# Inverse root of a variance in a retention layer: ScalarE square root and VectorE reciprocal, or a power on GpSimd

## The chip, the cores and the metric

One core of a Trainium2 chip. The kernel is a two-layer decoder in one program. The time is device time in microseconds (us) of one execution, lower is better.

## The reference, cut to what matters

x is 32 sequences of 128 tokens with 256 features, ctx has the same shape. Six sublayers follow one another, each adding to x; the change is in the second, a retention layer with 16 heads of 16 features:

```python
q = einsum('bld,hde->bhle', layernorm(x), W_Q);  k, v = the same from ctx with W_K, W_V
q, k = xpos(q), xpos(k, downscale=True)               # rotation with a scale
sim = einsum('bhnd,bhsd->bhns', q, k) * decay_mask    # 128 x 128 for each head
ret = einsum('bhns,bhsd->bhnd', sim, v)
mu, var = ret.mean(-1), ret.var(-1)                   # over the 16 features of a head
ret = (ret - mu) / sqrt(var + 1e-5)
out = ret * silu(layernorm(x) @ g_w.T + g_b) @ out_w.T + out_b
x = x + out
```

The change concerns `1 / sqrt(var + 1e-5)`: one number for each token and head.

## The kernel before, in words

The stage is the function `retention`. It works in float32 with matrix products in three float16 terms: each operand is split into a high part (a float16 copy, made by ScalarE) and a low part (the difference, made by GpSimd or VectorE).

The 32 sequences go in 8 groups of 4 (`NG`, `GB`). A group has 16 units (`UNITS`): a unit is 4 heads of one sequence. For a unit n TensorE computes the scores into PSUM (`score`, L1313), VectorE multiplies by the causal mask into `sim` (`mask`, L1399), ScalarE makes the high part `simh` (`sim_high`, L1541), GpSimd or VectorE the low part `siml` (`low`, L1637 or L1405), and TensorE multiplies both with v into `pO` (`retain`, L1329). Which engine makes the low part is fixed by the unit's place in its group: `DVE_LOW = (2, 7, 12)` are VectorE's, the other 13 GpSimd's.

After 8 units, half a group (m counts the halves, 16 in all), ScalarE squares `pO` (`square`, L1547), VectorE sums the squares per head and scales them to the variance `var` (`vary`, L1410 and L1412), a tile of 128 tokens x 32 (2 sequences x 16 heads). v's weights are centred in advance, so no mean has to be taken off. Then ScalarE takes the square root (`deviate`, L1552), VectorE the reciprocal (`invert`, L1417), GpSimd multiplies the gate by it (`scale`, L1645), and VectorE multiplies the retained values by that (`gated`, L1423). The result of a whole group is transposed, split (`gated_high`, `gated_low`), projected and added to x (`add_out`, L1432).

The projections for later groups run between the units: the context's split (`context_low`, L1619), the rotations of k and q (L1383 on VectorE, `add_turned`, L1626, on GpSimd), their low parts (`low_part`, L1632), the row statistics and a power for the layer norm (`power_of_var`, L1615: `rs.ve` to the power -0.5, 4 columns). The projections of the last group end in the sixth group's units, so the last two groups have none beside them.

Every engine has its own program, one instruction after another, in the order of a common step counter t: unit n is scored at t = n, its work on the other engines has fixed lags, and so has the work for a group:

```python
def each_step(run):
    for t in range(FIRST * UNITS, LAST * UNITS + 8):
        run(t)
```

`due(t, at)` gives the group whose work is due at a distance `at`, `pair(t, first, second)` the half group. An engine that waits at one instruction holds up all that stand behind it in its program. The rings limit how far the engines can be apart: `sim` has 4 buffers (`SIMS`; `mask` of unit n waits for the low part of unit n - 4), `simh` and `siml` 5 (`RING`), the scores 2; `retain` comes 4 steps behind `score` (`LAG`).

ScalarE works from function tables. The gate uses Silu, the variance Sqrt, the rest Copy, Identity and Square. The stage loads Silu's table at its start; where the function asks for another, a load stands ahead of it.

`power` is a tile of 128 x 64 elements of -0.5, filled at the start of the program.

Of the kernel before, what the change touches and what calls it, by code (L numbers as in the profile page):

```python
# [9 lines left out]
ALU = mybir.AluOpType  # L10
ACT = mybir.ActivationFunctionType
# [3 lines left out]
P = 128  # L15
# [8 lines left out]
NH, HD = 16, 16  # L24
# [1065 lines left out]
def retention(nc, sems, X, ident, power, A, ahead):  # L1090
# [11 lines left out]
    GATES = 4  # L1102
    LAG = 4
    FIRST, LAST = -3, NG + 2
    DVE_LOW = (2, 7, 12)
    with ExitStack() as scope:
        c = Core(nc, scope, sems, "r_")
        names = "QKgVo"
# [6 lines left out]
        s = {n: c.sem(n) for n in (  # L1115
            "weights_high weights_low v_summed v_centred tables_in bias_in bias_high bias_low made "
            "rstd shifted xn turned xh xl ctx_in ctx_h ctx_l k_projected k_cos k_sin k_added kh kl "
            "q_projected q_cos q_sin q_added qh ql gate_projected gate v_projected vh vl scored masked simh low_dve low_pool "
            "retained squared var_sum var deviated inverted scaled gated gated_turned gh gl out_projected x_done").split()}
        cleared = [c.sem(f"cleared{i}") for i in range(HALVES)]  # L1120
        stored = {n: [c.sem(f"{n}_stored{i}") for i in range(2)] for n in "qk"}
        loaded = {n: [c.sem(f"{n}_loaded{i}") for i in range(HALVES)] for n in "qk"}
# [19 lines left out]
        sim = [c.sb(f"sim{i}", [P, UNIT * S]) for i in range(SIMS)]  # L1142
        simh, siml = ([c.sb(f"{n}{i}", [P, UNIT * S], f16) for i in range(RING)] for n in ("simh", "siml"))
        sq = ahead.area[:, spare + DC * GT:spare + DC * GT + 2 * D].rearrange("p (h e) -> p h e", e=HD)
        varsum, var, dev, inv = (c.sb(n, [P, 2, 2 * NH]) for n in ("varsum", "var", "dev", "inv"))
        gh, gl = (c.sb(n, [P, DC, GT], f16) for n in ("gh", "gl"))
        pA4 = pA[:, :, :].rearrange("p a (b t) -> p (a b) t", t=D)
        pB4 = pB[:, :, :].rearrange("p a (b t) -> p (a b) t", t=D)
# [12 lines left out]
        def due(t, at):  # L1161
            g = (t - at) // UNITS
            return g if (t - at) % UNITS == 0 and 0 <= g < NG else None

        def unit(t, lag):
            n = t - lag
            return n if 0 <= n < NG * UNITS else None

        def pair(t, first, second):
            for hf, at in enumerate((first, second)):  # L1170
                g = due(t, at)
                if g is not None:
                    return 2 * g + hf
            return None

        def by_dve(n):
            return n % UNITS in DVE_LOW

        def lows_dve(n):
            return n // UNITS * len(DVE_LOW) + sum(u < n % UNITS for u in DVE_LOW)  # L1180

# [6 lines left out]
        with nc.Block() as block:  # L1188
# [180 lines left out]
            def _(dve):  # L1369
# [42 lines left out]
                    dve.tensor_scalar(var[:, m % 2, :], varsum[:, m % 2, :], 1.0 / HD, LN_EPS * RET * RET, ALU.mult, ALU.add)\  # L1412
                       .then_inc(s["var"], 1)

                def invert(m):
                    dve.wait_ge(s["deviated"], m + 1)
                    dve.reciprocal(inv[:, m % 2, :], dev[:, m % 2, :]).then_inc(s["inverted"], 1)  # L1417

                def gated(m):
                    g, hf = m // 2, m % 2  # L1420
                    at = gate[g % GATES][:, 2 * hf:2 * hf + 2, :].rearrange("p b d -> p (b d)")
# [12 lines left out]
                def step(t):  # L1434
                    n = unit(t, 0)
                    if n is not None:
                        mask(n)
                    n = unit(t, 2)
                    if n is not None and by_dve(n):
                        low(n)  # L1440
                    for b, at in enumerate((-48, -47, -46, -44)):
                        g = due(t, at)
                        if g is not None:
                            rs.rows(dve, X, g, b)
                    g = due(t, -40)
                    if g is not None:
                        rs.combine(dve, g)
                    g = due(t, -38)
                    if g is not None:
                        dve.wait_ge(s["rstd"], g + 1)  # L1450
                        dve.scalar_tensor_tensor(shift[:, :], rs.mean[:, :], -1.0, rstd[:, :], ALU.mult, ALU.mult)\
                           .then_inc(s["shifted"], 1)
                    for at, n, part in ((-34, "k", "cos"), (-33, "k", "sin"), (-23, "q", "cos"), (-22, "q", "sin")):
                        g = due(t, at)
                        if g is not None:
                            rotate(n, part, g)
                    g = due(t, -27)
                    if g is not None:
                        rows_low(g)
                    g = due(t, -18)  # L1460
                    if g is not None:
                        v_low(g)
                    m = pair(t, 15, 23)
                    if m is not None:
                        vary(m)
                    m = pair(t, 16, 24)
                    if m is not None:
                        invert(m)
                    m = pair(t, 19, 27)
                    if m is not None:  # L1470
                        gated(m)
                    g = due(t, 35)
                    if g is not None:
                        gated_low(g)
                    g = due(t, 38)
                    if g is not None:
                        add_out(g)
# [20 lines left out]
            def _(act):  # L1498
# [48 lines left out]
                    act.activation(sq[:, :, :], pO[m % 2][:, :].rearrange("p (h e) -> p h e", e=HD), ACT.Square)\  # L1547
                       .then_inc(s["squared"], 1)

                def deviate(m):  # L1550
                    act.wait_ge(s["var"], m + 1)
                    act.activation(dev[:, m % 2, :], var[:, m % 2, :], ACT.Sqrt).then_inc(s["deviated"], 1)  # L1552

                def gated_high(g):
                    act.wait_ge(s["gated_turned"], DC * (g + 1))
                    if g > 0:
# [3 lines left out]
                def step(t):  # L1560
                    n = unit(t, 1)
                    if n is not None:
                        sim_high(n)
                    g = due(t, -40)
                    if g is not None:
                        context_high(g)
                    for b in range(GB):
                        g = due(t, -36 + b)
                        if g is not None:
                            norm(g, b)  # L1570
                    g = due(t, -29)
                    if g is not None:
                        high("k", g)
                    g = due(t, -28)
                    if g is not None:
                        rows_high(g)
                    g = due(t, -21)
                    if g is not None:
                        take_gate(g)
                    g = due(t, -19)  # L1580
                    if g is not None:
                        v_high(g)
                    g = due(t, -18)
                    if g is not None:
                        high("q", g)
                    m = pair(t, 14, 22)
                    if m is not None:
                        square(m)
                    m = pair(t, 16, 24)
                    if m is not None:  # L1590
                        deviate(m)
                    g = due(t, 34)
                    if g is not None:
                        gated_high(g)
# [15 lines left out]
            def _(pool):  # L1610
# [19 lines left out]
                def low_part(n, g):  # L1630
                    pool.wait_ge(s[n + "h"], g + 1)
                    pool.tensor_tensor(split[n][:, 1, :, :], turned[n][:, :, :], split[n][:, 0, :, :], ALU.subtract)\  # L1632
                        .then_inc(s[n + "l"], 1)

                def low(n):
                    pool.wait_ge(s["simh"], n + 1)
                    pool.tensor_tensor(siml[n % RING][:, :], sim[n % SIMS][:, :], simh[n % RING][:, :], ALU.subtract)\  # L1637
                        .then_inc(s["low_pool"], 1)

                def scale(m):  # L1640
                    g, hf = m // 2, m % 2
                    at = gate[g % GATES][:, 2 * hf:2 * hf + 2, :].rearrange("p b (h e) -> p (b h) e", e=HD)
                    pool.wait_ge(s["inverted"], m + 1)
                    pool.wait_ge(s["gate"], g + 1)
                    pool.tensor_tensor(at, at, spread(inv[:, m % 2, :], HD), ALU.mult).then_inc(s["scaled"], 1)  # L1645

                def step(t):
                    g = due(t, -39)
                    if g is not None:
                        power_of_var(g)  # L1650
                    n = unit(t, 1)
                    if n is not None and not by_dve(n):
                        low(n)
                    g = due(t, -38)
                    if g is not None:
                        context_low(g)
                    g = due(t, -32)
                    if g is not None:
                        add_turned("k", g)
                    g = due(t, -28)  # L1660
                    if g is not None:
                        low_part("k", g)
                    g = due(t, -21)
                    if g is not None:
                        add_turned("q", g)
                    g = due(t, -17)
                    if g is not None:
                        low_part("q", g)
                    m = pair(t, 17, 25)
                    if m is not None:  # L1670
                        scale(m)
                each_step(step)


# [1297 lines left out]
```

## Time and profile before

| | |
|---|---|
| median of 3 runs | 1957.37 us (1951.77, 1957.37, 1957.83) |
| the profiled execution | 1951.77 us, span 1949.8 us |
| mean granted TensorE clock | 0.766 |
| busy share of the span | TensorE 68%, VectorE 58%, ScalarE 37%, GpSimd 34% |
| retention stage | its first low part starts at 296.8 us, its last scaling at 557.7 us |

The span runs from the first to the last instruction. Times in the rows are counted from its start. A tile's name has its stage ahead of it: `r_` is the retention stage; the area `ahead` holds the crossed products and the squares here. PE is TensorE, PEld its weight loads, DVE VectorE, ACT ScalarE, POOL GpSimd.

### The profile page before, as it was taken

How to read it: one execution, taken by the hardware profiler on the slowest of the kernel's cores; microseconds unless marked ns; L12 is line 12 of the kernel's file. 1: busy time of each engine (PE TensorE's matmuls, PEld its weight loads, DVE VectorE, ACT ScalarE, POOL GpSimd, SP SyncE). 2: the span in 40 equal slices, each digit the busy share in tenths (PEclk: the TensorE clock that was granted, in tenths of full speed). 3: DMA queues.
4: the chain of work that ended last, by engine and by line, in shares of the span. 5: the costliest groups of instructions: out<-in, count | busy, mean ns of one | idle time of the engine just before them, and what ended most of it. 6: DMA issues, size and time to landing. Idle time of an engine off the chain costs nothing. (4 is left out here: it accounts for less than half of the span.)

```text
span 1949.8 us, 34577 instructions
## 1 busy us (share of the span) xinstructions
PE 1323.8 (68%) x12171; PEld 1021.5 (52%) x12172; DVE 1138.4 (58%) x2119; ACT 713.2 (37%) x1206; POOL 660.2 (34%) x575
## 2 busy tenths in 40 slices
PE   3777567878743002999999435784588873379997
PEld 2555335666633002999999335642355552246665
DVE  4777537788747531555555465338477764754444
ACT  1222335665511121444444111023266773223343
POOL 1111149887731483000000374006188795000000
PEclk9877777888755555999999755555688885579999
DMA  7100266555300462222212431003733310000000
GB/s 276 66 0 0 63 123 123 74 100 86 45 1 1 168 209 70 66 65 65 61 60 62 174 87 44 2 1 61 141 85 61 67 30 1 1 1 22 22 22 22
DMA packets 109788, 127.92 MB, mean 66 GB/s; under 512 B 11508, under 2 KB 97910, under 8 KB 107256
## 3 DMA queue, kind: packets, MB, share of 16 engines
q1 hardware_dynamic: 103544, 109.78, 23.9%
q0 software_dynamic: 6144, 16.79, 2.5%
q8 instruction: 65, 1.06, 0.3%
q14 instruction: 35, 0.29, 0.1%
HBM read 72.89 MB, written 45.61 MB: 61 GB/s over the span
## 5 line engine op out<-in xcount | busy, mean ns | idle before, releaser
L2598 POOL TENSOR_TENSOR q_pl<-q_ex,q_ph 128x512 f16<-128x512 f32 x128 | 147.1, 1163 | 41.3 <-ACT q_ph L2552 40.7
L1803 POOL DMA_INDIRECT l_XN<-slot_results,slot x32 | 32.6, 1019 | 353.0 <-POOLq L47 344.2
L1637 POOL TENSOR_TENSOR r_siml<-r_sim,r_simh 128x512 f16<-128x512 f32 x104 | 125.2, 1215 | 33.0 <-ACT r_simh L1541 33.0
L2401 DVE TENSOR_REDUCE q_mx<-q_pS 128x4 f32<-128x512 f32 x128 | 86.7, 685 | 73.7 <-PE q_pS L2329 73.1
L966 PE MATMUL mt_pU<-mt_xh,mw_w 128*128 128x256 f16 x624 | 116.2, 274 | 1.5 <-DVE mt_xl L1054 1.5
L966 PE MATMUL mt_pV<-mt_xh,mw_w 128*128 128x256 f16 x624 | 116.2, 274 | 0.0
L1541 ACT ACTIVATE r_simh<-r_sim 128x512 f16<-128x512 f32 x128 | 80.0, 628 | 92.3 <-DVE r_sim L1399 89.1
L1399 DVE TENSOR_TENSOR r_sim<-r_pS,r_causal 128x512 f32<-128x512 f32 x128 | 86.4, 680 | 45.1 <-PE r_pS L1313 44.2
L977 PE MATMUL mt_pY<-mw_w,mt_hh 128*128 x624 | 106.4, 273 | 1.0 <-DVE mt_hl L1068 1.0
L953 PE MATMUL mt_turn<-ident,mt_xin 128*128 128x128 f32 x156 | 24.0, 277 | 119.1 <-DMA mt_xin<-slot_rows 119.1
L2820 DVE TENSOR_TENSOR s_hc<-s_h,s_pC 128x512 f32<-128x512 f32 x64 | 44.0, 688 | 101.9 <-ACT s_h L2789 101.9
L2759 PE MATMUL s_pU<-s_XH,s_w 128*128 (+1 forms) x288 | 99.1, 386 | 2.6 <-PEq L2662 2.6
L2546 ACT ACTIVATE q_ex<-q_pE 128x512 f32<-128x512 f32 x128 | 76.6, 599 | 64.7 <-PE q_pE L2350 40.2
L2748 PE MATMUL s_pY<-s_w,s_hh 128*128 128x256 f16 x576 | 99.5, 273 | 0.7 <-DVE s_hl L2803 0.7
L761 POOL DMA_INDIRECT slot_rows<-mw_rows,slot x64 | 79.5, 1243 | 55.8 <-PEq L751 36.6
L2789 ACT ACTIVATE s_h<-s_pU,s_b 128x512 f32<-128x512 f32 x72 | 49.5, 688 | 127.1 <-PE s_pU L2759 127.1
L1060 DVE TENSOR_TENSOR ahead<-mt_pU,ahead 128x512 f32<-128x512 f32 x78 | 53.9, 692 | 68.2 <-ACT ahead L1016 68.2
L1022 ACT ACTIVATE mt_hh<-ahead 128x512 f16<-128x512 f32 x78 | 49.2, 630 | 121.0 <-DVE ahead L1063 121.0
L1068 DVE TENSOR_TENSOR mt_hl<-ahead,mt_hh 128x512 f16<-128x512 f32 x78 | 54.0, 693 | 54.3 <-ACT mt_hh L1022 54.3
L966 PE MATMUL mt_pU<-mt_xl,mw_w 128*128 128x256 f16 x312 | 85.6, 274 | 0.0
L966 PE MATMUL mt_pV<-mt_xl,mw_w 128*128 128x256 f16 x312 | 85.6, 274 | 0.0
L977 PE MATMUL mt_pY<-mw_w,mt_hl 128*128 x312 | 85.0, 273 | 0.0
(492 smaller groups left out, 4164.8 us busy)
## 6 DMA issues: line engine op xcount, KB each, us to landing
ahead<-in_L_ffn_W SPq DMA_DIRECT2D x12, 1024.0 KB
slot_rows<-zeros SPq DMA_DIRECT2D x3, 3328.0 KB, 22.3
mt_xin<-slot_rows SPq DMA_DIRECT2D x39, 256.0 KB, 2.8
slot_results<-mt_yout SPq DMA_DIRECT2D x39, 256.0 KB, 2.2
r_kstack<-k_bounce SPq DMA_DIRECT2D x48, 128.0 KB, 4.7
r_qstack<-q_bounce SPq DMA_DIRECT2D x48, 128.0 KB, 6.1
q_Q<-m_bounce SPq DMA_DIRECT2D x24, 256.0 KB, 6.4
X<-in_x SPq DMA_DIRECT2D x4, 1024.0 KB
```

The costliest lines, as they stand in the source:

```text
L761: pool.indirect_dma_start(rows[:, :], bass.IndirectOffsetOnAxis(ap=slot[:, k, b:b + 1], axis=0), rowsN[:, b, :], None).then_inc(scattered, 16)
L966: last = pe.matmul(ps[half][:, j, :], W[x][:, e, dc, cols], (xh, xl)[y][p][:, dc, :], start=(m == 0), stop=(m == len(steps) - 1))
L977: last = pe.matmul(pY[:, a, :], (hh, hl)[x][half][:, j, a * P:(a + 1) * P], W3[y][:, e, half * HALF + j, :], start=half == 0 and j == 0 an ...
L1068: dve.tensor_tensor(hl[half][:, :, :], h[half][:, :, :], hh[half][:, :, :], ALU.subtract)\
L1399: dve.tensor_tensor(sim[n % SIMS][:, :].rearrange("p (h t) -> p h t", t=S), pS[n % 2][:, :].rearrange("p (h t) -> p h t", t=S), repeat(tab ...
L1541: act.activation(simh[n % RING][:, :], sim[n % SIMS][:, :], ACT.Copy).then_inc(s["simh"], 1)
L1637: pool.tensor_tensor(siml[n % RING][:, :], sim[n % SIMS][:, :], simh[n % RING][:, :], ALU.subtract)\
L2401: dve.tensor_reduce(mx[:, at:at + UNIT], pS[n % 2][:, :, :], AX, ALU.max).then_inc(s["taken"], 1)
L2546: act.activation(ex[n % 3][:, :], pE[n % 2][:, :], ACT.Exp, scale=ATT).then_inc(s["exp"], 1)
L2598: pool.tensor_tensor(pl[n % RING][:, :], ex[n % 3][:, :], ph[n % RING][:, :], ALU.subtract)\
L2748: last = pe.matmul(pY[:, b, :], (hh, hl)[x][j % RING][:, b * S:(b + 1) * S], W2[y][:, j, :], start=False, stop=False, skip_group_check=True)
L2759: last = pe.matmul(pU[j % RING][:, :], W1[x][:, j, dc, :], (XH, XL)[y][:, dc, bass.ds(g * GT, GT)], start=(n == 0), stop=(n == len(steps) ...
```

## The change

The square root on ScalarE and the reciprocal on VectorE are gone, with the tile `dev` and its semaphore. In their place GpSimd computes `inv = var ** -0.5` in one instruction of 128 x 32 elements per half group, with the tile `power` as its exponents. It stands at the step at which ScalarE had the root, behind GpSimd's other work of that step and one step ahead of `scale`. Two more units of each group have their low part made by VectorE: 5 of 16 in place of 3.

```diff
-    DVE_LOW = (2, 7, 12)
+    DVE_LOW = (1, 4, 7, 10, 13)
...
-        varsum, var, dev, inv = (c.sb(n, [P, 2, 2 * NH]) for n in ("varsum", "var", "dev", "inv"))
+        varsum, var, inv = (c.sb(n, [P, 2, 2 * NH]) for n in ("varsum", "var", "inv"))
...
-                def invert(m):
-                    dve.wait_ge(s["deviated"], m + 1)
-                    dve.reciprocal(inv[:, m % 2, :], dev[:, m % 2, :]).then_inc(s["inverted"], 1)
...
-                    m = pair(t, 16, 24)
-                    if m is not None:
-                        invert(m)
...
-                def deviate(m):
-                    act.wait_ge(s["var"], m + 1)
-                    act.activation(dev[:, m % 2, :], var[:, m % 2, :], ACT.Sqrt).then_inc(s["deviated"], 1)
...
-                    m = pair(t, 16, 24)
-                    if m is not None:
-                        deviate(m)
...
+                def invert(m):
+                    pool.wait_ge(s["var"], m + 1)
+                    pool.tensor_tensor(inv[:, m % 2, :], var[:, m % 2, :], power[:, 0:2 * NH], ALU.pow)\
+                        .then_inc(s["inverted"], 1)
...
+                    m = pair(t, 16, 24)
+                    if m is not None:
+                        invert(m)
                     m = pair(t, 17, 25)
                     if m is not None:
                         scale(m)
```

## Rows read from the trace of the kernel before

**Rows 1.** Windows: start:end, length, busy us (xinstructions) of PE, PEld, DVE, ACT, POOL.

```profile
296.80:328.00 31.20, 25.04 (x342) 19.37 (x341) 23.76 (x42) 20.16 (x31) 28.39 (x23) 0.83 0.62 112
328.00:361.30 33.30, 27.18 (x350) 20.65 (x349) 26.05 (x46) 21.58 (x33) 29.79 (x25) 0.81 0.58 97
361.30:397.80 36.50, 29.81 (x378) 23.59 (x377) 29.02 (x48) 22.13 (x34) 29.84 (x25) 0.83 0.55 87
397.80:433.20 35.40, 29.28 (x378) 23.32 (x377) 28.93 (x48) 22.04 (x34) 29.74 (x24) 0.84 0.53 90
433.20:468.10 34.90, 28.37 (x378) 23.16 (x377) 27.87 (x45) 22.48 (x35) 29.86 (x25) 0.89 0.55 96
468.10:498.70 30.60, 24.78 (x364) 20.28 (x362) 24.25 (x34) 19.12 (x29) 24.59 (x20) 0.93 0.52 70
498.70:523.60 24.90, 18.41 (x287) 15.86 (x288) 17.72 (x29) 11.09 (x21) 17.76 (x17) 0.66 0.61 79
523.60:546.50 22.90, 16.62 (x271) 13.98 (x267) 16.52 (x26) 10.85 (x20) 16.57 (x16) 0.72 0.01 1
```

**Rows 2.** Waits from 290 to 559 us: total us, times, longest.

```profile
ACT r_simh L1541 <- DVE r_sim L1399: 89.1, 82, 3.2
DVE r_sim L1399 <- PE r_pS L1313: 44.2, 39, 2.7
POOL r_siml L1637 <- ACT r_simh L1541: 33.0, 28, 2.6
```

**Rows 3.** Groups of ScalarE from 290 to 558 us: busy us, mean ns | idle before.

```profile
L1552 ACT ACT_TABLE_LOAD x6 | 7.7, 1283 | 0.1
L1535 ACT ACT_TABLE_LOAD x5 | 6.4, 1283 | 0.1
L1552 ACT ACTIVATE r_dev<-r_var 128x32 f32<-128x32 f32 x16 | 3.6, 225 | 13.2 <-DVE r_var L1412 13.2
```

**Rows 4.** Groups of VectorE from 290 to 558 us.

```profile
L1405 DVE TENSOR_TENSOR r_siml<-r_sim,r_simh 128x512 f16<-128x512 f32 x24 | 25.5, 1064 | 0.0
```

**Rows 5.** GpSimd's low parts, from the page's costliest groups.

```profile
L1637 POOL TENSOR_TENSOR r_siml<-r_sim,r_simh 128x512 f16<-128x512 f32 x104 | 125.2, 1215 | 33.0 <-ACT r_simh L1541 33.0
```

**Rows 6.** ScalarE's instructions in order of time, 343 to 346 us: start, us.

```profile
343.16 0.63 ACT L1541 ACTIVATE r_simh<-r_sim 128x512 f16<-128x512 f32 x1 [1.96 <-DVE r_sim L1399]
343.81 1.28 ACT L1535 ACT_TABLE_LOAD   x1
345.11 1.02 ACT L1535 ACTIVATE r_gate<-r_pA 128x1024 f32<-128x1024 f32 x1
```

**Rows 7.** Small groups of GpSimd in the whole program: three powers, one add.

```profile
L1615 POOL TENSOR_TENSOR r_rstd<-r_rs_ve,power 128x4 f32<-128x4 f32 x8 | 8.1, 1018 | 36.5 <-DVE r_rs_ve L93 36.5
...
L2097 POOL TENSOR_TENSOR ly_me<-ly_ss,ly_eps 128x4 f32<-128x4 f32 x8 | 2.3, 285 | 9.3 <-ACT ly_sq L2086 9.0
...
L1931 POOL TENSOR_TENSOR lo_cn<-lo_css,lo_half 64x1 f32<-64x1 f32 x1 | 0.5, 541 | 0.0
L1930 POOL TENSOR_TENSOR lo_vn<-lo_vss,lo_half 32x1 f32<-32x1 f32 x1 | 0.5, 539 | 2.0 <-DVE lo_css L1952 2.0
```

**Rows 8.** VectorE and GpSimd in order of time, 364 to 369 us.

```profile
364.13 0.68 DVE L1399 TENSOR_TENSOR r_sim<-r_pS,r_causal 128x512 f32<-128x512 f32 x1
...
364.54 2.13 POOL L1632 TENSOR_TENSOR r_ksplit<-r_kturned,r_ksplit 128x1024 f16<-128x1024 f32 x1
364.73 2.49 DVE L1405 TENSOR_TENSOR r_siml<-r_sim,r_simh 128x512 f16<-128x512 f32 x1
...
366.62 1.61 POOL L1637 TENSOR_TENSOR r_siml<-r_sim,r_simh 128x512 f16<-128x512 f32 x1
```

**Rows 9.** VectorE in order of time at the stage's end.

```profile
554.94 1.23 DVE L1432 SCALAR_TENSOR_TENSOR X<-r_pB,X 128x1024 f32<-128x1024 f32 x1 [5.57 <-PE r_pB L1349]
...
557.27 0.35 DVE L1417 RECIPROCAL r_inv<-r_dev 128x32 f32<-128x32 f32 x1 [0.30 <-ACT r_dev L1552]
558.80 0.69 DVE L1423 TENSOR_TENSOR r_gate<-r_pO,r_gate 128x512 f32<-128x512 f32 x1 [1.17 <-POOL r_gate L1645]
```

More of the change, by code:

```diff
@@ L1118, in retention @@
             "q_projected q_cos q_sin q_added qh ql gate_projected gate v_projected vh vl scored masked simh low_dve low_pool "
-            "retained squared var_sum var deviated inverted scaled gated gated_turned gh gl out_projected x_done").split()}
+            "retained squared var_sum var inverted scaled gated gated_turned gh gl out_projected x_done").split()}
         cleared = [c.sem(f"cleared{i}") for i in range(HALVES)]
```

## The prediction

> **What bounds the stage now.** I read the page first for the share of each engine over the whole span; no engine is near full, so the share of the span says nothing about one stage. The change touches the retention stage only, so I cut that stage into windows, each ending where GpSimd starts the gate scaling of the first half of a group [rows 1]. Compare in each row the length with the busy time of each engine. In the five windows from 328.0 to 498.7 us GpSimd is the fullest engine: 29.8 us of 33.3, 29.8 of 36.5, 29.7 of 35.4, 29.9 of 34.9, 24.6 of 30.6. VectorE and TensorE follow at 26 to 30. In the last two full windows nobody is full (GpSimd 17.8 of 24.9 and 16.6 of 22.9). The waits [rows 2] then tell what the rest is: ScalarE's split waits for the mask (89.1 us), the mask for the scores (44.2 us), GpSimd's low part for ScalarE's high part (33.0 us). So this is a ring of four engines, in which GpSimd has the least to spare: 3.5 to 7.1 us per window, 40 us in the seven, and 2.8 us in the first.
>
> **What the change takes away.** ScalarE loses 16 square roots of 225 ns, 3.6 us, and with them the switches between two function tables: 6 loads ahead of the square root and 5 ahead of the gate's Silu, all 1283 ns, 14.1 us [rows 3]. Copy, Square and Identity never have a load ahead of them, so nothing else needs one. VectorE loses 16 reciprocals of 0.35 us, 5.6 us [rows 9]. GpSimd hands 2 of its 13 low parts of each group to VectorE: 16 in all, at 1215 ns each [rows 5], 19.4 us less on GpSimd, against 16 x 1.06 us, 17 us, more on VectorE (1064 ns is today's mean, with what it waits inside) [rows 4].
>
> A load costs what its row shows: it starts at 343.81, and the Silu behind it at 345.11, 0.02 us after the 1.28 us are over [rows 6]. The Trainium skill (ScalarE: Activation LUTs, What ACT_TABLE_LOAD costs) adds a drain of about 1.38 us to each switch, 2.66 us in all. By that the 11 loads would be worth 29 us instead of 14; the rows show no gap of that size behind the load.
>
> **What the change adds: 16 powers on GpSimd.** The row of 128x32 elements is not in this trace. Its neighbours are [rows 7]: a power of 128x4 elements takes 1018 ns, one of 64x1 541 ns and one of 32x1 539 ns. Half the partitions change nothing; three more columns cost 477 ns, so 159 ns a column. An add of 128x4 on the same engine takes 285 ns, so it is the power itself that is dear and not the start of an instruction. A line through the two sizes gives 0.541 + 31 x 0.159 = 5.5 us for 32 columns. From above: all that 128x4 takes over the add, put down to its 4 columns, is 183 ns a column and 0.285 + 32 x 0.183 = 6.1 us. From below: if the columns beyond the fourth cost no more than those of a subtraction (1215 ns / 512, 2.4 ns), 1.1 us. I take 5.5 us, as the only two sizes of the same operation lie on that line; 16 of them are 88 us. The code replaces a path of 0.23 us on ScalarE and 0.35 us on VectorE by this.
>
> **The two extra low parts are not free on GpSimd either.** Three rows show it [rows 8]: VectorE's low part starts at 364.73 while GpSimd works from 364.54 for 2.13 us, and lasts 2.49 us where the mask ahead of it, of the same size, took 0.68, that is, until GpSimd is through plus its own time; GpSimd's next subtraction then lasts 1.61 us against a mean of 1.215. Two instructions that read two SBUF tiles each on these engines take turns. The Trainium skill says the same (SBUF — State Buffer, Who interferes with whom): VectorE's second SBUF input and GpSimd's reads go through one shared interface, held for the whole instruction. So each low part moved to VectorE gives back 0.4 us to GpSimd's time: 16 x 0.4 = 6 us.
>
> **The sum.** A window with two powers gains on GpSimd -2 x 1.215 + 2 x 0.4 + 2 x 5.5 = +9.4 us. The busy times of the seven windows become 39.2, 39.2, 39.1, 39.3, 34.0, 27.2 and 26.0 us. Each is above its window's present length, by 5.9, 2.7, 3.7, 4.4, 3.4, 2.3 and 3.1 us: 25.5 us together. The first window has one power, 28.4 + 3.9 = 32.3 against 31.2: +1.1. At the end of the stage there is no other work to hide a power. The last half's variance waits for VectorE to add the group before (554.94), its reciprocal comes at 557.27 and the gating at 558.80 [rows 9]; from the variance to the scaling lie the root, the reciprocal and two hops, about 0.7 us, which becomes 5.5: +4.8. That is a floor of +31 us, with GpSimd never idle. It will not be quite that: a power holds up the scaling, VectorE's gating stands behind the scaling in its program, and behind it the next mask; the masks can run only four units ahead of the low parts. Against that, GpSimd has queued work behind most powers (the low part of k, the context's low part, the q rotation), so most of what it waits for now is ready by then. I leave 2 us of idle in each of eight windows, between 0 and the 3 to 7 of today: +16. Together +47 us. The removed 14.1 us of loads and 5.6 us of reciprocals lie on engines that then wait for GpSimd, so I count them at nothing; if GpSimd were not the bound, they would be worth something (third rival).
>
> The profiled execution took 1951.8 us, so the sum ends at 1999 us. The other two runs took about 1957.5, on which it would end at 2005; between the two I predict **2002 us**.
>
> **Rivals.**
> - *Forecast, 0.69:* GpSimd becomes the bound, +25 (the 6 us of turns and the residual idle small) to +62 us: 1977 to 2018.
> - *The powers also stop VectorE, 0.18.* Its low parts of units 1 and 7 of each group come up one to three steps behind a power, and as in [rows 8] they would stand still until it is over, with the masks of the next units behind them. GpSimd would then find no work after the power for about the length of one round of mask, split and low part, 0.68 + 0.63 + 0.7 us [rows 6, 8] plus the hops, say 2.7 us. For 16 powers that is +43 on the floor of 31: +74 us, 2029 on the same base. This is what the shared interface of the Trainium skill's SBUF page would do at its worst. Against it: behind each power of the groups with projections GpSimd's queue holds the gate scaling, two or three low parts and one of the larger subtractions, some 4 us of work that is ready.
> - *The power doesn't grow with its columns, 0.08; the other side.* At 1.1 us each, 16 powers cost 17.6 us, the moved low parts give 19.4 - 6: GpSimd is 4 us busier, within its idle time, and ScalarE is rid of 17.7 us that stand between masks and low parts, where GpSimd waits 33.0 us. I would give half of that: -9 us, 1946. The point from which it decides: a window has 5.7 us of idle to absorb on average, which with the 1.6 us gained by the moves pays for two powers of 3.6 us. Under about 3 us the change wins, over about 4 it loses. For it speaks that only 1 and 4 columns are measured. By the page on ScalarE's drain the win would be about -15 us.
> - *Between the two, 0.05:* powers of 3 to 4 us and no change that can be told.
>
> **How the numbers follow.** A difference of 0.3% (6 us) is about what a measurement of this kernel can tell. Slower: 0.69 + 0.18 + a part of the last, 0.88; same 0.04; faster 0.08. The range goes from the forecast's low end with slightly cheaper powers, 1974, to the second rival plus the dearer power (16 x 0.6 = 10 us), 2038; what is left out is the third and fourth case and the edges.
>
> **What the profile after should show.** Sixteen rows of a power with 32 columns, 5.5 us each on GpSimd, right behind a variance; no table load in the retention stage; GpSimd above 90% busy from about 328 us until the last low part, with windows of about 41 us instead of 35; its wait for ScalarE's high part cut from 33 to under 15 us; the masks now waiting for GpSimd's low parts, which is none of today's long waits; VectorE's 40 low parts with a mean above 1.1 us. The later stages keep their lengths and start 47 us later. I am wrong if a power of 32 columns takes 1 to 3 us, or if GpSimd is still idle for 5 us a window beside powers of 5.5.

## The result, and the profile after

The kernel after takes 2030.5 us in the median (2026.6 to 2033.8, 4 runs), the kernel before 1957.1 (1951.8 to 1957.8, 4 runs): ratio 1.0381, 95% interval 1.0354 to 1.0407, 3.8% slower. The profiled execution has a span of 2030.2 us against 1949.8; these two lie 80 us apart where the medians lie 73, as the profiled execution before was the shortest of its four.

Where the 80 us lie is seen by cutting the trace at the first low part and at the start of the last scaling of the gate. Start:end, length, busy us of PE, PEld, DVE, ACT and POOL, then the mean granted TensorE clock, the DMA share and GB/s, in the kernel after:

```profile
0.00:296.20 296.20, 186.06 (x970) 131.39 (x972) 181.03 (x366) 82.41 (x144) 54.59 (x45) 0.79 0.31 88
296.20:633.00 336.80, 211.69 (x2772) 167.66 (x2770) 214.37 (x318) 133.51 (x204) 276.42 (x165) 0.74 0.39 61
633.00:2030.20 1397.20, 932.83 (x8431) 725.32 (x8431) 761.13 (x1436) 479.97 (x832) 398.29 (x368) 0.75 0.21 58
```

and in the kernel before:

```profile
0.00:296.80 296.80, 186.89 (x970) 132.04 (x972) 180.12 (x366) 82.45 (x144) 54.67 (x45) 0.80 0.32 88
296.80:557.70 260.90, 205.45 (x2772) 164.40 (x2770) 198.29 (x318) 150.83 (x231) 207.55 (x164) 0.81 0.49 79
557.70:1949.80 1392.10, 931.47 (x8431) 725.07 (x8431) 760.03 (x1436) 479.95 (x832) 397.94 (x368) 0.75 0.21 58
```

The middle stretch goes from 260.9 to 336.8 us, +75.9; what follows is 5.1 us longer with the same instructions and busy times that differ by at most 1.4 us. In the middle GpSimd works 276.4 us in place of 207.6, +68.9. The mean granted TensorE clock of the middle is lower too, 0.74 against 0.81, and TensorE is busy 6 us longer; no run separates what this adds.

The windows of the kernel after that answer to [rows 1]:

```profile
296.20:333.05 36.85, 26.18 (x348) 19.95 (x346) 29.14 (x44) 20.56 (x31) 33.07 (x23) 0.78 0.75 124
333.05:374.00 40.95, 26.79 (x348) 20.91 (x348) 29.50 (x45) 19.32 (x29) 38.70 (x25) 0.75 0.49 80
374.00:420.30 46.30, 31.48 (x376) 24.63 (x376) 30.92 (x47) 19.32 (x29) 38.32 (x25) 0.76 0.43 68
420.30:465.50 45.20, 29.36 (x376) 23.40 (x376) 31.16 (x47) 19.32 (x29) 38.24 (x24) 0.80 0.45 73
465.50:511.90 46.40, 31.86 (x376) 24.48 (x376) 29.97 (x44) 19.29 (x29) 38.34 (x24) 0.79 0.39 60
511.90:549.60 37.70, 25.06 (x356) 20.68 (x356) 24.48 (x33) 14.43 (x22) 32.73 (x20) 0.77 0.39 65
549.60:583.70 34.10, 18.32 (x292) 15.55 (x292) 19.22 (x29) 11.41 (x19) 25.80 (x16) 0.65 0.29 31
583.70:616.80 33.10, 17.10 (x272) 14.19 (x272) 16.15 (x24) 9.86 (x16) 24.72 (x15) 0.65 0.01 1
```

GpSimd's busy time in each is near what was forecast (38.3 us where 39.2 was expected). What is off is its idle time: 3.8, 2.3, 8.0, 7.0, 8.1, 5.0, 8.3 and 8.4 us, 51 us in all, where 16 were allowed. In the last two windows, which had 7.1 and 6.3 us of idle before, the windows are longer by 9.2 and 10.2 us, nearly two whole powers.

The powers themselves, and GpSimd's low parts, in the kernel after (busy us, mean ns | idle before):

```profile
L1623 POOL TENSOR_TENSOR r_siml<-r_sim,r_simh 128x512 f16<-128x512 f32 x88 | 106.5, 1221 | 40.5 <-ACT r_simh L1534 40.4
L1628 POOL TENSOR_TENSOR r_inv<-r_var,power 128x32 f32<-128x32 f32 x16 | 86.9, 5430 | 17.6 <-DVE r_var L1412 17.5
```

Who waits now (the answers to [rows 2], us in total, times, longest):

```profile
ACT r_simh L1534 <- DVE r_sim L1399: 162.7, 85, 8.6
DVE r_gate L1419 <- POOL r_gate L1636: 58.3, 12, 7.6
...
PE r_pO L1329 <- DVE r_gate L1419: 50.6, 10, 7.4
POOL r_siml L1623 <- ACT r_simh L1534: 40.4, 19, 4.8
```

The second and third line are the new ones. VectorE waits 58 us for GpSimd's scaling, and TensorE 51 us for VectorE's gating, which frees its accumulator `pO`. GpSimd, whose wait for the high parts was to fall from 33 us, waits 40.

One of these waits in order of time:

```profile
413.75 5.43 POOL L1628 TENSOR_TENSOR r_inv<-r_var,power 128x32 f32<-128x32 f32 x1
...
416.19 0.68 DVE L1405 TENSOR_TENSOR r_siml<-r_sim,r_simh 128x512 f16<-128x512 f32 x1
...
419.16 1.14 POOL L1623 TENSOR_TENSOR r_siml<-r_sim,r_simh 128x512 f16<-128x512 f32 x1
420.27 1.05 POOL L1636 TENSOR_TENSOR r_gate<-r_gate,r_inv 128x512 f32<-128x512 f32 x1
421.28 2.26 POOL L1623 TENSOR_TENSOR r_siml<-r_sim,r_simh 128x512 f16<-128x512 f32 x2
421.35 0.69 DVE L1419 TENSOR_TENSOR r_gate<-r_pO,r_gate 128x512 f32<-128x512 f32 x1 [4.48 <-POOL r_gate L1636]
...
422.19 0.20 PE L1329 MATMUL r_pO<-r_v,r_simh 128*128 128x16 f16 x2 [4.97 <-DVE r_gate L1419]
```

Read it from the end. TensorE wants to write the next half group into one of its two accumulators (the tiles `pO`) and stands for 4.97 us, because VectorE hasn't read the half group before last out of it. VectorE stands for 4.48 us at the gating, because the gate isn't scaled. GpSimd scales at 420.27, because the power took from 413.75 to 419.18 and one low part stood between. Behind VectorE's gating and one more subtraction stands the next mask (423.09), and behind that the next high part (423.81). GpSimd has two low parts and one larger subtraction left after the scaling and then waits. So a late scaling does two things at once: it holds VectorE's program, with the masks in it, and it keeps TensorE from its accumulator.

The second row of that fence matters too: VectorE's low part, with two inputs from SBUF, ran in the midst of the power and took 0.68 us. It is no exception: 14 of VectorE's 40 low parts lie wholly inside a power, and each of them took 0.68 us.

### The profile page after: what moved, and what is told of

It is laid out like the page before. It is cut to its first block and busy times, and to the rows that moved or that the text cites. A ratio compares the mean times of both kernels' runs of the same rounds, so it can differ in the third digit from the quotient of the medians.

```text
span 2030.2 us, 34550 instructions
## 1 busy us (share of the span) xinstructions
PE 1330.6 (66%) x12171; PEld 1024.4 (50%) x12172; DVE 1156.5 (57%) x2119; ACT 695.9 (34%) x1179; POOL 729.3 (36%) x575
## 5 line engine op out<-in xcount | busy, mean ns | idle before, releaser
L1623 POOL TENSOR_TENSOR r_siml<-r_sim,r_simh 128x512 f16<-128x512 f32 x88 | 106.5, 1221 | 40.5 <-ACT r_simh L1534 40.4
L1329 PE MATMUL r_pO<-r_v,r_simh 128*128 128x16 f16 x1024 | 56.8, 173 | 64.2 <-DVE r_gate L1419 50.6
L1628 POOL TENSOR_TENSOR r_inv<-r_var,power 128x32 f32<-128x32 f32 x16 | 86.9, 5430 | 17.6 <-DVE r_var L1412 17.5
L1329 PEld LDWEIGHTS r_pO<-r_v,r_simh 128*128 128x128 f16 x1024 | 51.9, 102 | 70.1 <-issue 52.7
```

What stands on the lines that cost most here:

```text
L1329: last = pe.matmul(pO[m % 2][:, b % 2 * D + h * HD:b % 2 * D + (h + 1) * HD], (simh, siml)[x][n % RING][:, j * S:(j + 1) * S], vs[y][g % K ...
L1628: pool.tensor_tensor(inv[:, m % 2, :], var[:, m % 2, :], power[:, 0:2 * NH], ALU.pow)\
```

## The experiments

Each was timed against the kernel before on its own chip; ratios are to that, with a 95% interval. The expectations speak of an occupancy theory (the prediction's: GpSimd is the fullest engine, its sum of work counts), a lockout theory (its second rival: VectorE's low parts stand still behind a power) and a release theory, formed from the waits above: variance, power, scaling and gating are one chain, which must be through before TensorE's accumulator is free, so that each power counts in full.

**Half the columns.** VectorE also fills `inv` with 1 at its start, for which GpSimd waits; that part of the edit isn't shown.

```diff
-                    pool.tensor_tensor(inv[:, m % 2, :], var[:, m % 2, :], power[:, 0:2 * NH], ALU.pow)\
+                    pool.tensor_tensor(inv[:, m % 2, 0:16], var[:, m % 2, 0:16], power[:, 0:16], ALU.pow)\
```

> The kernel after, but each power is taken of 16 of the 32 columns only; the other columns' factors stay at 1, so half the heads are not normalised. A power should take about 2.9 us instead of 5.43. Release theory (the variance, the power, the scaling and VectorE's gating are one chain, and until it is through TensorE may not write the next half group into its accumulator, so every power counts in full): 16 x 2.5 us less, about 1990 us. Occupancy theory (GpSimd is the fullest engine and only its sum of work counts): with powers under 3.6 us GpSimd fits into the windows of before again, about 1957 us. Lockout theory (VectorE's low parts stand still behind a power): between them, about 1980 us.

Measured: 1992.4 us, ratio 1.0198 (1.0166 to 1.0229). A power takes 2.90 us, VectorE's wait for the scaling falls from 58.3 to 29.8 us. From after (1.0381) that is 36 us less for 16 x 2.53 = 40 us less of powers: 0.9 us per us. That is the release theory's number, to 2 us; the 1957 of the occupancy theory is far off, and so is the lockout theory's 1980 (ratio 1.012). The windows say the same of occupancy: the three longest, cut at the scalings, last 40.6 to 40.9 us with GpSimd busy for 33.9 in each, 83%, no fuller than in the kernel after.

**One column.** The same edit with 1 for 16; 31 of the 32 columns of `inv` stay at 1.

> The kernel after, but each power is taken of 1 of the 32 columns; the other factors stay at 1. A power should take 0.54 us. Release theory: 16 x 4.9 us less than after, 1952 us, and on one line with the run of 16 columns. Occupancy theory: the same as with 16 columns. What is left against the kernel before is the worth of the removed table loads, roots and reciprocals less the moved low parts: if the loads mattered, 1945 us or less.

Measured: 1963.3 us, ratio 1.0041 (1.0025 to 1.0056). A power takes 0.55 us. The step from 16 columns gives 31 us for 38 us less, 0.8 us per us; with intervals of 0.3% on each run this can't be told from the 0.9 of the first step. Over both steps it is 66 us for 78. The release theory's 1952 was missed by 11 us: not every us of a power shows in the time, and some 8 us above the kernel before stay even with powers of 0.55 us. Later runs look for these.

**The scaling right behind the power.**

```diff
                     m = pair(t, 16, 24)
                     if m is not None:
                         invert(m)
-                    m = pair(t, 17, 25)
-                    if m is not None:
                         scale(m)
```

> The kernel after, with the gate scaling right behind the power in GpSimd's program, ahead of the low part (and, in the second half, of the small power of the layer norm) that stands between them now. GpSimd does the same work in another order. Release theory: the chain is shorter by one low part of 1.15 us for each of 16 halves and by 1.0 us in five of them, less what a low part comes later: 10 to 23 us less, 2007 to 2020 us. Occupancy theory: no change, 2030 us.

Measured: 2025.5 us, ratio 1.0356 (1.0323 to 1.0389), against 1.0381 (1.0354 to 1.0407) of after: 5 us less in the medians, with intervals that overlap. It falls short of the release theory's 10 us, and by itself it settles nothing between the two. Its waits say why so little came of it:

```profile
PE r_pO L1329 <- POOL r_siml L1623: 47.5, 17, 6.7
```

TensorE's 50.6 us of waiting for the gating are gone from the list, and 47.5 us of waiting for GpSimd's low parts, 3.3 us in the kernel after, stand in their place. The low part that was passed is late in its turn. So the accumulator isn't the only thing that a power delays: every low part behind it in GpSimd's program is held up as well, and `retain` needs those.

**The power off the chain.** VectorE multiplies by the gate at once, GpSimd by the inverse root afterwards:

```diff
                     if u % 8 == 0 and m >= 2:
                         pe.wait_ge(s["gated"], m - 1)
+                        pe.wait_ge(s["squared"], m - 1)
...
                 def gated(m):
-                    dve.wait_ge(s["scaled"], m + 1)
+                    dve.wait_ge(s["retained"], UNITS // 2 * (m + 1))
+                    dve.wait_ge(s["gate"], g + 1)
...
                 def scale(m):
-                    pool.wait_ge(s["gate"], g + 1)
+                    pool.wait_ge(s["gated"], m + 1)
...
-                    m = pair(t, 17, 25)
+                    m = pair(t, 20, 28)
                     if m is not None:
                         scale(m)
```

(the transposes then wait for `scaled`, and `vary` for the inverse of two halves before).

> The kernel after, with the order of two products exchanged: VectorE multiplies the retained values by the gate as soon as they are there, which frees TensorE's accumulator, and GpSimd multiplies the product by the inverse root three steps later than now, before the transposes. The whole power stays on GpSimd, 5.43 us each. Release theory: the powers leave the chain; what stays is GpSimd's own work, 1985 to 2000 us. Occupancy theory: no change, about 2030. Lockout theory: VectorE still stands behind powers with its low parts, 2015 us or more.

Measured: 2002.0 us, ratio 1.0237 (1.0202 to 1.0271): 28 us less than after, with all 16 powers of 5.43 us still there. Four of its windows, cut at the same scalings:

```profile
382.30:424.00 41.70, 29.09 (x381) 23.20 (x380) 31.72 (x49) 19.32 (x29) 38.32 (x24) 0.88 0.44 77
424.00:465.50 41.50, 29.13 (x375) 23.05 (x374) 31.13 (x48) 19.32 (x29) 38.38 (x25) 0.81 0.47 77
465.50:508.10 42.60, 32.17 (x377) 24.68 (x376) 29.83 (x44) 19.28 (x29) 38.27 (x23) 0.74 0.42 63
...
571.40:598.70 27.30, 17.37 (x266) 14.49 (x265) 14.95 (x23) 9.13 (x15) 22.86 (x14) 0.63 0.01 2
```

GpSimd is as busy as in after (38.3 us) but in windows of 41.5 to 42.6 us: 90 to 92%. This is close to the picture that the prediction drew, a nearly full GpSimd, though with 3 to 4 us of idle where it had 2, and to its 2002 us. The waits are those of low parts that stand behind a power:

```profile
PE r_pO L1330 <- POOL r_siml L1627: 40.4, 17, 5.6
DVE r_sim L1400 <- POOL r_siml L1627: 22.4, 10, 3.5
```

So both theories are true of a part: taking scaling and gating out of the powers' way gives 28 us back (give or take 9, from the two intervals), and about 45 us of the loss stay with a GpSimd that is nearly full. Two limits of this split have to be said. The edit takes away VectorE's stand at the gating and TensorE's wait for the accumulator together, so it doesn't tell which of the two cost more. And the 28 us aren't all the powers': the same exchange gives 11 us to the kernel before (below).

**The list of units alone.**

```diff
-    DVE_LOW = (2, 7, 12)
+    DVE_LOW = (1, 4, 7, 10, 13)
```

> The kernel before with only the list of units changed: VectorE makes 5 of 16 low parts. Root and reciprocal stay. The prediction counted this edit as relief of GpSimd (19.4 us less, 6 us back): if GpSimd's work is what counts, 1950 us or less. If VectorE's place in the ring counts more (a low part stands behind the next two masks there, and may wait for GpSimd), it costs: the run with powers of 1 column ended 8 us above the kernel before although it has no table loads, which would put this one at 1965 us or more.

Measured: ratio 1.0035 (1.0021 to 1.0050), 1962.7 against 1956.1: about 7 us slower. GpSimd now waits 50.4 us for high parts where it waited 33.0, so the relief became idle time, and TensorE waits for VectorE's low parts:

```profile
PEld r_pO L1329 <- DVE r_siml L1405: 13.2, 13, 2.1
...
PE r_pO L1329 <- DVE r_siml L1405: 10.2, 9, 1.9
```

In the kernel before these two rows are

```profile
PEld r_pO L1329 <- DVE r_siml L1405: 3.9, 9, 0.9
...
PE r_pO L1329 <- DVE r_siml L1405: 2.2, 8, 0.8
```

In size this is the 8 us that the run with one column left.

**The power alone.** The kernel after with the old list.

> The kernel after with the old list, 3 low parts of 16 on VectorE; the power stays. If the moved low parts helped the kernel after, this one is slower than it, up to 13 us: 2043. If they cost it, it is faster by what the run of the list alone shows: 2020.

Measured: 2025.3 us, ratio 1.0346 (1.0321 to 1.0371). The two edits add up: 1.0346 times 1.0035 gives 1.0382, and both together measured 1.0381 (1.0354 to 1.0407). The power alone is nearly the whole loss.

**What the change removes, by itself.** The kernel before without `deviate`, VectorE's reciprocal taken of `var`:

```diff
-                    dve.wait_ge(s["deviated"], m + 1)
-                    dve.reciprocal(inv[:, m % 2, :], dev[:, m % 2, :]).then_inc(s["inverted"], 1)
+                    dve.wait_ge(s["var"], m + 1)
+                    dve.reciprocal(inv[:, m % 2, :], var[:, m % 2, :]).then_inc(s["inverted"], 1)
```

> The kernel before without the square root: VectorE takes the reciprocal of the variance itself, so the heads are scaled wrongly. All 11 table loads, 16 roots and one hop of the chain go, nothing is added. The worth of what the change removes: nothing if loads lie beside other work, 1955 us; up to 14 us plus 16 x 0.3 us if each lies on the ring's path, 1937. By the page on the function tables (the Trainium skill, ScalarE: Activation LUTs) up to 29 us.

Measured: ratio 1.0005 (0.9987 to 1.0022). The version leaves out the root, and all 11 loads and 16 roots are worth nothing that can be told, even where GpSimd isn't held up by powers: 14 us would be a ratio of 0.993.

**The exchanged products on the kernel before.** The edit of the fourth experiment, with root and reciprocal left as they were.

> The kernel before with the exchanged products: VectorE multiplies by the gate at once, GpSimd by the inverse three steps later. Root and reciprocal stay where they are. Release theory: the chain from the variance to the gating leaves the accumulator's path; it waited there for 8 to 11 us in all, so 5 to 10 us less, 1947 us. Occupancy theory: no change, 1955.

Measured: 1943.5 us, ratio 0.9943 (0.9924 to 0.9963), 11 us less than before. This wait of the kernel before is gone from the list, and the last scaling starts at 547.65 instead of 557.71:

```profile
PE r_pO L1329 <- DVE r_gate L1423: 11.3, 9, 2.3
```

This version is faster than both kernels, by 0.6% and 4%. It also changes what the power costs. With the exchange the power and the new list take the ratio from 0.9943 to 1.0237, 58 us; without it they take it from 1 to 1.0381, 75 us. So by the medians about 17 of the 28 us above are the powers', and 11 were there before them.

**Four variants of the exchange.** With the power and the old list:

> Exchanged products with the power on GpSimd and the old list (3 low parts of 16 on VectorE). With the power off the release chain GpSimd is the fullest engine at last, and the moved low parts should help there: the old list puts 2 of them per group back on GpSimd, 13 us in all, so by occupancy 2010 us or more against 2002. If the moved low parts cost in the ring whatever GpSimd's load, 1995.

Measured: 2001.8 us, ratio 1.0236 (1.0217 to 1.0256), the same as with the new list (1.0237). Here GpSimd waits 10.3 us for high parts in place of 19.3. The list neither helps nor costs here. Its relief of GpSimd and its cost in the ring may cancel, which the run can't tell from both being nothing; the expectation had only one or the other.

With root and reciprocal and the new list:

> Exchanged products with root and reciprocal, and the new list (5 low parts of 16 on VectorE). If the list costs by VectorE's place in the ring (a low part stands two units behind and TensorE waits for it), it costs here as in the kernel before, about 7 us: 1951. If it cost there through the chain to the accumulator, nothing: 1944.

Measured: 1960.9 us, ratio 1.0047 (1.0028 to 1.0066), 1% above the same with the old list: the list costs here even more than the 7 us. A part may be that the exchange does less with this list: TensorE's wait for the gating, gone with the old list, is still there.

```profile
PE r_pO L1330 <- DVE r_gate L1427: 6.5, 7, 1.6
```

No run tests this.

With the gating three steps earlier:

> Exchanged products with root and reciprocal, VectorE's gating three steps earlier (t = 16 and 24 in place of 19 and 27), since it needs only the retained values and the gate now. If the accumulator's release still holds the ring, faster than 1943; if VectorE then waits for the last retained unit instead, 1950 or more.

Measured: 1956.3 us, ratio 1.0011 (0.9998 to 1.0025): the whole gain of the exchange is lost. The time is the one expected for a VectorE that waits for the last retained unit, but the trace doesn't show that wait: none of the 16 gatings has idle time ahead of it. What it shows is the masks' wait for the scores at 51.2 us against 46.0, and ScalarE's for the masks at 91.7 against 84.2. Why the earlier gating costs is open.

Without the root:

> Exchanged products without the square root: the reciprocal is taken of the variance, so the heads are scaled wrongly; the 11 table loads are gone. In the kernel before, taking them out changed nothing. If they were hidden behind the chain to the accumulator, they show now: 1943 less up to 14 us. If they lie beside other work in any case, 1943.

Measured: 1942.1 us, ratio 0.9937 (0.9919 to 0.9956), level with the 0.9943 of the exchange. The table loads cost nothing that can be told here either.

## Why the prediction was right or wrong

**Direction and range:** slower was forecast with 0.88, and 2030.5 lies inside 1974 to 2038, but outside the forecast's own 1977 to 2018. The predicted 2002 was 28 us short. That the wider range holds 2030.5 is luck: its upper part was there for the second rival, whose mechanism didn't occur. And the prediction's own sign of being wrong came up, "if GpSimd is still idle for 5 us a window beside powers of 5.5": the idle time was 6.3 us a window on average, and 7 to 8 in five of the eight.

**The power's price: right.** 5.5 us forecast, 5.43 measured, and 2.90 with 16 columns, 0.55 with 1. The line through two small sizes held.

**GpSimd's work: right, a little high.** 38.3 us in a window for 39.2. Against the windows' old lengths GpSimd's own busy time alone makes +20 us (sum of the eight: 269.9 against 249.7) where the sum had +27. Nearly all of the difference is the term for taking turns, 0.4 us for each moved low part and 6 us in all: GpSimd's low parts fell from 125.2 to 106.5 us, by 18.7 where 19.4 less 6 had been counted. The reading of [rows 8] was right for that one pair and didn't hold on average.

**The end of the stage: right.** +4.8 was forecast for the last power; from 616.8 to 633.0 it is 16.2 us against 11.2 between the last two scalings before, +5.0.

**The residual idle: wrong, and this is the miss.** The sum allowed 2 us of idle per window, since "GpSimd has queued work behind most powers" and "most of what it waits for now is ready by then". Measured were 51 us where 16 stood: 35 us too little here, less the 6 us too much in the turns, make about the 28 us. The sentence before it had named the mechanism (the scaling held up, VectorE's gating behind it, the masks behind that), and the sum then gave it nearly nothing. TensorE's wait for the accumulator, the other half, was not in the argument, although the code has it in `retain` and the trace before had 11.3 us of it. The exchange of the products gave 28 us back. That this equals what the forecast was short of is in part chance, since 11 us of it are what the same exchange gives to the kernel before.

**The second rival had the number and not the cause.** It said 2029 us, with VectorE stopped by a power and GpSimd out of work for 2.7 us after each. VectorE is stopped, but at the gating, not at its low parts: their median is 682 ns over 40, and all 14 that lie inside a power took 0.68 us. By the Trainium skill (SBUF — State Buffer, Who interferes with whom) the shared interface is held for the whole instruction; the trace agrees for the large subtractions (2.49 us, [rows 8], and up to 2.37 in the kernel after) and not for the power (0.68).

**The moved low parts: wrong sign.** They were counted as 13 us of relief to GpSimd. Alone they cost 7 us (1.0035). GpSimd wasn't full in the kernel before, so its relief became idle time, while TensorE waits 10.2 us in place of 2.2 for low parts that VectorE makes, one step later than GpSimd would and behind masks. That this wait is the 7 us is argued from the rows and not tested by a run.

**What is removed: right for the wrong reason.** It was put at nothing because the engines would wait for GpSimd. It is nothing in the kernel before as well (1.0005), and the third rival's 9 us for it were not there: with powers of 0.55 us the kernel is still 0.4% slower than before. The larger figure that the Trainium skill (ScalarE: Activation LUTs, What ACT_TABLE_LOAD costs) gives for a switch could not show in the time, as even the 1283 ns of the rows didn't.

**What the profile was to show:** sixteen powers and no table load in the stage, yes; windows of 41 us, no (46); GpSimd above 90%, no (83 to 85% in the three longest), and its wait for the high parts below 15 us, no (40.4). The wait of the masks for low parts stayed at 1.0 us, where it was to become long. VectorE's low parts have a mean of 1.066 us, not above 1.1. The last scaling comes 75 us later (633.0 against 557.7) where 47 were forecast for the later stages. The windows and these two waits say that GpSimd alone was not yet the bound.

## What to carry to other kernels

A long instruction on a nearly full engine can cost twice: by the engine's sum of work, and by what stands behind it, in the engine's own program and in the chain to a buffer's release. Before adding one, follow its result to the next engine's wait and to the buffer that this frees; if that chain closes on the engine which feeds the ring, count nearly the whole duration (here 0.8 to 0.9 us per us). Moving a factor past the step that reads the accumulator shortens the chain without making anything faster, and can be worth more than the saved instructions: it gave 0.6% to the kernel before, where eleven vanished table loads gave nothing. The gain hangs on where the steps stand: with the gating three steps earlier, or with the other list, it was gone.

## What the runs showed of the hardware that was not expected

GpSimd's power costs by the column, as forecast, and evenly up to 32 columns: 0.55 us for 128x1, 1.02 for 128x4 [rows 7], 2.90 for 128x16, 5.43 for 128x32, which is about 157 ns for each further column, against 2.4 ns per column in its subtraction of 128x512. And while such a power runs, a VectorE instruction with two SBUF inputs wasn't held up (0.68 us in all 14 cases), where the same instruction beside a large GpSimd subtraction took 2.49 us [rows 8].
